# Spectral convolution on a 16-image batch: row stores and loads ahead of the weights in SyncE's queue

### What does this kernel compute?

```python
# x: (16, 128, 128, 32) float32, NHWC; w1, w2: (32, 32, 32, 32, 2)
def _gn(v, G=32, eps=1e-05):             # 32 groups of one channel each
    g = v.reshape(B_, H_, W_, G, C_ // G)
    m, s = mean and var of g over (H, W)
    return ((g - m) / jnp.sqrt(s + eps)).reshape(v.shape)

def _L0_conv_ref(x, w1, w2):
    ft = jnp.fft.rfft2(transpose(x, (0, 3, 1, 2))) / scale
    ft[:, :, :32, :32]  = einsum('bctq,dctq->bdtq', ft[:, :, :32, :32],  w1c)
    ft[:, :, -32:, :32] = einsum('bctq,dctq->bdtq', ft[:, :, -32:, :32], w2c)
    out = jnp.fft.irfft(ft, n=W, axis=-1) * scale   # inverse along W alone
    return transpose(out, (0, 2, 3, 1))

return x + _L0_conv_ref(_gn(x), w1, w2)
```

### Which lines change?

In SyncE's program for the second stage, the block that issues the weights goes from ahead of a step's row store and row load to behind them, and a call issues one half of the pair instead of both. Pair 2 (steps 4 and 5) was issued whole in pass n = 1, ahead of the store of row 0; now its first half is issued in pass 2, behind the load of row 3, and its second half in pass 3, behind the load of row 4. Pair 3 (steps 6 and 7) was issued whole in pass 3, ahead of the store of row 2; now its halves come in passes 4 and 5, behind the loads of rows 5 and 6. The counts that the program waits for before it overwrites weights are the same.

```diff
             load_rows(0)
             load_rows(1)
             for n in range(NI):
-                if n % 2 == 1 and n + 3 < NI:
-                    sp.wait_ge(mixed, MIXES * (n + 1))
-                    for s in range(2):
-                        load_weights((n + 3) // 2, s)
                 if n >= 1:
                     store_rows(n - 1)
                     if n + 1 < NI:
                         sp.wait_ge(l_out[(n - 1) % 2], 16 * 2 * G4 * ((n - 1) // 2 + 1))
                         load_rows(n + 1)
+                r = n // 2 + 1
+                if 2 <= r < NI // 2:
+                    sp.wait_ge(mixed, MIXES * (2 * r - 2))
+                    load_weights(r, n % 2)
             store_rows(NI - 1)
```

### What does the profiler show before the change?

How to read it: one execution, slowest core, us unless ns; L and a number is a source line. 1 busy time by engine, 2 the same in 40 slices (tenths; PEclk the granted TensorE clock), 3 DMA queues, 4 the chain that set the end, 5 groups by cost and what they waited for, 6 DMA issues and landing times.

```text
span 619.3 us, 12380 instructions
## 1 busy us (share of the span) xinstructions
PE 492.6 (80%) x4736; PEld 418.7 (68%) x4736; DVE 370.9 (60%) x672; ACT 378.7 (61%) x994; POOL 329.4 (53%) x330
## 2 busy tenths in 40 slices
PE   0899999999999999999997887599267942985960
PEld 0778888888888888888885676477256741764740
DVE  3558876797779777977755342477064612662661
ACT  1887888788888888888875578065424540462100
POOL 2287678766976697668769956066023330600000
PEclk9999999999999999999999799699779985997886
DMA  8803696659766876686993979999989988989876
GB/s 360 349 2 103 171 268 211 187 170 253 220 183 178 238 230 186 195 207 189 221 220 98 205 202 194 167 203 214 135 204 150 222 174 203 135 204 205 115 160 135
DMA packets 43050, 118.72 MB, mean 192 GB/s; under 512 B 3952, under 2 KB 36720, under 8 KB 36848
## 3 DMA queue, kind: packets, MB, share of 16 engines
q1 hardware_dynamic: 42992, 117.93, 79.8%
HBM read 67.58 MB, written 50.33 MB: 190 GB/s over the span
## 4 chain that ended last, share of the span: by engine, by line
PE 43%; DVE 17%; DMA 15%; ACT 8%; SPq 7%; issue 4%; POOL 3%; POOLq 0%
DVE rows L463 8%; PE bank L574 8%; DMA ubuf<-low_rows 7%; PE bank L587 7%; PE bank L656 7%; ACT fbuf L414 5%; PE bank L560 4%; PE bank L605 4%; PE bank L606 4%; SPq L269 3%; PE bank L634 3%; DMA rows<-low_rows 3%; PE bank L636 3%; DVE rows L533 2%; SPq L261 2%
## 5 line engine op out<-in xcount | busy, mean ns | idle before, releaser
L450 ACT ACTIVATE bd<-spec 32x256 f32<-32x256 f32 x256 | 107.0, 418 | 117.0 <-PE bank L636 113.9
L414 ACT ACTIVATE fbuf<-bank,mb 128x128 f32<-128x128 f32 x512 | 158.5, 492 | 19.7 <-PE bank L574 17.8
L574 PEld LDWEIGHTS bank<-const,bd 128*128 128x128 f32 x1024 | 127.7, 195 | 17.7 <-issue 15.8
L574 PE MATMUL bank<-const,bd 128*128 128x128 f32 x1024 | 134.9, 278 | 2.7 <-ACT fbuf L414 2.7
L463 DVE TENSOR_TENSOR rows<-bank,rows 128x512 f32<-128x512 f32 x104 | 114.9, 1175 | 35.7 <-PE bank L560 35.7
L656 PE MATMUL bank<-const,spec 128*128 128x256 f32 x256 | 75.3, 441 | 59.8 <-DVE ubuf L533 49.2
L372 POOL TENSOR_TENSOR ubuf<-fbuf,mb 128x512 f32<-128x512 f32 x64 | 82.2, 1285 | 44.2 <-issue 40.8
L656 PEld LDWEIGHTS bank<-const,spec 128*128 128x128 f32 x256 | 52.1, 216 | 72.0 <-DVE ubuf L533 52.4
L560 PE MATMUL bank<-const,ubuf 128*128 128x128 f32 x512 | 79.8, 289 | 14.7 <-DVE rows L463 10.4
L560 PEld LDWEIGHTS bank<-const,ubuf 128*128 128x128 f32 x512 | 66.0, 195 | 27.1 <-issue 26.6
L373 POOL TENSOR_TENSOR ubuf<-fbuf,mb 128x512 f32<-128x512 f32 x64 | 82.1, 1283 | 0.0
(11 more groups left out here) (70 smaller groups left out, 763.9 us busy)
## 6 DMA issues: line engine op xcount, KB each, us to landing
out_dram<-rows SPq DMA_DIRECT2D x13, 1024.0 KB, 4.4
low_rows<-rows SPq DMA_DIRECT2D x26, 512.0 KB, 6.3
rows<-x_in_dram SPq DMA_DIRECT2D x9, 1024.0 KB
rows<-x_in_dram SPq DMA_DIRECT2D x18, 512.0 KB
rows<-x_in_dram SPq DMA_DIRECT2D x4, 2048.0 KB
rows<-w_dram SPq DMA_DIRECT2D x16, 512.0 KB, 9.1
ubuf<-low_rows SPq DMA_DIRECT2D x32, 256.0 KB, 10.7
rows<-low_rows SPq DMA_DIRECT2D x32, 256.0 KB, 12.0
```

Source lines behind the costliest of these rows:

```text
L414: last = nc.scalar.activation(F[:, 1:FW, ch], a_bank[g % 2][:, c * H:(c + 1) * H], ACT.Copy, scale=rstd[:, par * C + ch:par * C + ch + 1])
L450: last = nc.scalar.activation(BD[v % BDN][part, :, :, to * B:(to + 1) * B], sn[part, s, u * KQ:(u + 1) * KQ], ACT.Copy)
L574: last = nc.tensor.matmul(a_bank[g % 2][:, c * H:(c + 1) * H], XC[g % NXC][:, c, :], along_h, start=True, stop=True)
```

### How long did it take before?

| | before |
|---|---|
| time, median of 3 runs | 622.46 us (620.41 to 624.35) |
| profiled execution, time / span | 621.1 us / 619.3 us |
| busy share PE / DVE / ACT / POOL | 80% / 60% / 61% / 53% |
| queue 1 (data) | 117.93 MB, 79.8% of 16 engines |
| mean granted TensorE clock | 0.927 |
| DMA share in 400 to 600 us, in stretches of about 20 us | 0.87 to 1.17 |

### What was predicted before the run?

The prediction took transfers to set the last stage's pace, with the weights becoming a link of the chain. Its terms, 50 plus about 30 less 8, were put at 70 us, taken as 63: 685 us, between 648 and 706.

### What happened to the run time?

The kernel now needs 12.8% more time.

The changed kernel takes 700.79 us, the median of 4 runs (699.53 to 704.22), against 621.43 us for the kernel before beside it: a ratio of 1.1278 (95% interval 1.1219 to 1.1337), slower by 79 us. The profiled execution has a span of 698.6 us where the one before had 619.3.

A forecast was written before the change was run, and what follows sets the result against it.

The forecast's parts named there:

- The starting point: Last stage: transfers set the pace, DMA share near nine tenths in every slice, each row waiting for its own load.
- The even rows: Last stage: row 0's store leaves some 11 us earlier; row 2's correction begins near 435 us rather than 452.
- a link of the chain: Second weight half of steps 4 and 5, behind row 2's store and row 4's load, delays step 4's mixes and row 3's corrections.
- The terms of the first pair: Up to step 4: halves issued and landed behind rows, prepared by 514 us; step 4 begins 50 us late.
- The second pair: Next pair after step 4 begins: two 20 us steps, store, load and weight half take 95 to 105 us against 70, about 30 more.
- The last pair: End of the last stage: no weights are left to load, so 8 us are given back.
- The allowance for less contention: Whole last stage: less contention than in the old rows lowers the summed slowdown from 70 us to 63.
- The way to the other side: Last stage: half lands before PE asks, stores' earlier start shortens the stage to about 602 us; faster by over 1%, chance 0.07.

### Why the prediction of a slowdown held, and which terms were mis-sized

The main cause of the 79 us: the second half of each late weight pair goes out only behind the store of row 2r-2 and the load of row 2r, and the first mixes of step 2r need it. TensorE stood still for 62.0 us ahead of step 4 and 61.8 us ahead of step 6, until GpSimd had prepared that half. With the half issued right behind the first half and all else left as changed, the kernel took 652.4 us instead of 700.8; with the half moved by one place only, ahead of the load of row 2r, it took 667.9; with rows first but whole pairs in their old passes it took 630.3.

- **The starting point** was read a little too broadly. The prediction had the DMA share near nine tenths in every slice of the last stage, and each row waiting for its own load. The last two slices stand at 0.7 and 0.6; in the trace before, the corrections of rows 2 and 4 waited 18 and 23 us for their loads, those of rows 3, 5 and 7 only 2 to 5, and that of row 6 waited for TensorE. The terms of the sum do not rest on this.
- **The even rows gain.** The prediction had row 0's store leave some 11 us earlier and row 2's correction begin near 435 us instead of 452. They came 13.1 us earlier and at 436.7. The gain is real and buys nothing here, since the next step of TensorE waits for weights.
- **The second half becomes a link of the chain.** SyncE takes its program in order. After the half's last issue, at 498.8 us, it issued nothing until row 3 was corrected, at 536.1. That correction is interleaved with step 4's mixes, which began at 511.5 us, behind the half. So store, load, weight half, preparation and mixes follow one another, and transfers and matmuls take turns. The Trainium skill, page "DMA: Bandwidth & Descriptors", section "Anatomy of one DMA — SWDGE (gpsimd) path", says that semaphore waits happen on the issuing sequencer and not in the DMA engines; this trace agrees for SyncE, with 37.3 us for its longest wait of this kind.
- **The terms of the first pair** came out nearly as forecast. Predicted from the old queue: first half issued by 463 us, row 2's store landed by 478, second half landed by 508, step 4 begun at 514. Measured: 463.0, 477.9, 506.6 and 511.5. Step 4 was 47.7 us late where 50 was forecast.
- **The second pair was mis-sized.** The forecast was 95 to 105 us against 70, about 30 more; it measured 106.6 against 70.7, which is 36 more. The forecast counted two steps of 20 us and one store, load and half; by the prices it had read from the old queue these come to about 90 (40 + 15.3 + 21.9, 8 to land and 5 to prepare), so its 95 to 105 was not worked out from them. The path in the trace has one step (24.6 us to row 3's last correction), the store of row 3 (12.9 to its landing), row 5's load and the first half (20.4), the store of row 4 (14.9), row 6's load and the second half to its landing (29.0), and the preparation (4.9): 106.7 us. The corrections of row 4 run beside it and end before their store gets its turn. So the first half is in the path too, as the store of row 4 stands behind it, and the forecast's count left that out, while the second step that it had counted is not in the path. That the term came within 36 - 30 = 6 us is in part luck: 90 us would have made 20 of it.
- **The last pair** gave back 4.4 us (80.5 from step 6 to the end, against 84.9), where 8 was forecast. No row of the old trace stood behind the 8. The three stretches make up the spans, so 47.7 + 35.9 - 4.4 = 79.2 us is their difference but for rounding.
- **The allowance for less contention failed.** The terms 50 + 30 - 8 make 72, which the prediction put at 70, and 7 was taken off because fewer transfers would compete. A load with a half behind it took 20.9 us in place of 21.9, a store behind a half 14.8 in place of 15.3: 1 us at most for each. That allowance and the second pair's 6 us are most of the 16 us by which the forecast of 685 fell short of 700.8.
- **The way to the other side**, about 602 us if the half landed before TensorE asked, had its condition fail by far: TensorE could have gone on at about 450 us, and the half landed at 506.6. Even with whole pairs behind the row loads of their old passes, where steps 4 and 6 began no later than before the change, the kernel took 630.3 us, since weights behind the load of an even row hold up the store of the odd row next to it: row 5's load started 9.2 us later than before, and its correction 9.0 us.

### What carries over to other kernels?

In a queue that takes its program in order, a transfer's real price is the waits that stand ahead of it: list them, and ask which engine needs the transfer and whether that engine's work releases the queue's next wait. Before the change the weights held up row 2's store by 23 us, and still every later place for them that was measured made the kernel slower. And take a change in a queue apart by the order in which the queue sees the transfers, one move at a time: a pass number or a line's place in the program can hide that two variants share a place. Here the prices of the moves run from 8 to 33 us, and the dearest is the one that puts a row load ahead of the second weight half.

### What did the runs show of the hardware?

- The time to issue one weight half of 2 MB differs with what was issued just ahead of it. Behind a row load it took 15.3 to 18.3 us in these runs; for the changed kernel's half at 481.51 us it was 17.3, 13.8 of them in one of its four issues, where the shortest took 0.42. Behind the first half it took 9.3 to 10.2 us, and directly behind a row store 6.3 and 7.1. In the changed kernel the last bytes of this half landed 10.1 us after its last issue began. The Trainium skill, page "DMA: Bandwidth & Descriptors", section "Issuing engines are not separate DMA queues", calls the time to initiate a DMA usually small relative to the DMA itself; here 17.3 of the 25 us from this half's first issue to its landing were issue, and the measurement decides.
- A DMA share near 1 did not go with one rate: in 450 to 512 us the changed kernel showed 0.93 at 152 GB/s, the kernel before 1.01 at 188.
- TensorE's granted clock was 0.52 over the 62 us in which it stood still, close to the lower of its two levels (1.2 GHz), and the first mixes behind them took 0.21 us per four in the chain where later ones took 0.15. Over the 15 such pieces at the start of step 4 that is about a microsecond, too little to explain 79.
